# A two-layer decoder on eight cores: another order of service, with 120 in place of 101 unread products on TensorE

## The diff under test

The five strings of `ORDERS` are replaced; no function changes. PE's string has 120 in place of 101 entries `2`, so `keep_busy` issues 19 products more. All other pieces of work are the same, in another mixture of the two groups and, on SP, ACT and POOL, of the loading and splitting of the weights.

```diff
--- before.py
+++ after.py
@@ -84,23 +84,23 @@
 
 ORDERS = {
     "SP":
-        "220022211200221120220122212222000000111100010101011111",
+        "222200121222002112200222112222000000111100100100111111",
     "PE":
-        "2222222222222222222222022222220010200100101001110112202210122122222122212202222022202202222210222200"
-        "1122222100001100000001020211110111000001001110100010000000100000001000000000000000000000000000000000"
-        "0000111100011001110000011111111011111111110111100011111111111111111011111101011011111011111111010100"
-        "0001001110000020000122201122122221110111111110111010211100012222000010000000010222122222121022221100"
-        "100100111111111101000100010011111001101111111121211",
+        "2222222222220222222200102221101000201110122012012212201022222212222122222222202222202220222010222221"
+        "0012222010000001000010120121110111000001001111000001000001000011111001100111001110000000000000111111"
+        "0000000000000000000000000000000111001111111110111111100011111111111111110111111001111111110111100022"
+        "2010001110000000022200100221210212222221110111110011011110010111001000000010002222022221022212221222"
+        "120000110100011110011111111001000010202111112211122221122111121122211",
     "ACT":
-        "0000100222121010112021021211220220001222200110122221101000000000110000000000000011101010111111010011"
-        "11111101110110000011100011111110100010010100110101011000011011111111",
+        "0001022100112211002211202012212202202201000022122111101000000001010111101010000110000000000111101100"
+        "11111111011100001011000101111110000100101010001110011010001111111111",
     "POOL":
-        "0100222200110222211122222222200222000101000000000000000001010110111011111111111111111100110001100001"
-        "011111",
+        "0122002211220002112122222222222200000101000011011010000110000000000101111111111111111100110001001000"
+        "111111",
     "DVE":
-        "2000000100101110011001101111100001111000000000110000010110110100010000000000000000000111011011001110"
-        "1010111100011111111001110101111111110101100000000110110010111101111110000010110010000001111101101000"
-        "100111111010110111111",
+        "2000110000100111111000011011100001111000000000110000010110101100100111110101010000011100000000000000"
+        "1001101111100011111111001101111011111110000000001101010001011111111100100000011101000000011111001010"
+        "011001110111111111111",
 }
```

## The program it belongs to

```python
x = _layernorm(x + _L0_attn_ref(x, ...))             # linear attention, squared q and k
x = _layernorm(x + _L0_xattn_ref(x, ctx, ctx, ...))  # softmax over 128 context rows, 16 heads of 8
x = _layernorm(x + _L0_ffn_ref(x, ...))              # shared + 7 experts of width 352, top 1
x = _layernorm(x + _L1_attn_ref(x, ...))             # softmax, causal window of 64, 16 heads
x = _layernorm(x + _L1_xattn_ref(x, ctx, ...))       # softmax over the context, 16 heads
x = _layernorm(x + _L1_ffn_ref(x, ...))              # shared + 8 experts of width 64, top 2
# an expert:  y = (silu(x @ w_gate) * (x @ w_up)) @ w_down, weighted by the router
```

## The kernel as it stood

| | |
|---|---|
| time, median of 3 runs | 229.22 us (227.06 to 231.66) |
| profiled execution: time | 226.9 us |
| its slowest core's span (core 5) | 225.1 us |
| spans of the cores 0 to 7 | 223.1, 214.4, 217.3, 215.2, 220.5, 225.1, 224.5, 218.6 us |
| mean granted clock of the cores 0 to 7 | 0.940, 0.988, 0.978, 0.989, 0.963, 0.940, 0.942, 0.963 |
| PE, DVE, ACT, POOL busy (core 5) | 204.2, 132.1, 94.8, 85.3 us |
| the chain that ended last, by engine | PE 63%, DVE 13%, POOL 6%, DMA 5%, ACT 5% |
| granted clock of core 5, 40 slices | 9 in all slices but 32 to 36 (5, 5, 5, 5, 8) and the last (7) |

### Its profile

The page is one execution under the profiler, slowest core; times in us unless marked ns, Lnnn a source line. Parts: engine busy times, 40 slices in busy tenths (PEclk is TensorE's granted clock), DMA queues, the critical chain, the costliest instruction groups (busy, mean ns, idle before and its releaser), DMA issues.

```text
span 225.1 us, 5404 instructions; the slowest of 8 cores (214.4 to 225.1 us)
## 1 busy us (share of the span) xinstructions
PE 204.2 (91%) x2137; PEld 159.2 (71%) x2137; DVE 132.1 (59%) x373; ACT 94.8 (42%) x248; POOL 85.3 (38%) x118
## 2 busy tenths in 40 slices
PE   7988869999999999999999997999986999999870
PEld 2456434586899999999889685458755468898750
DVE  0268537745786458686495457745816724367963
ACT  2077604577535556455434531152450036226320
POOL 9409874265456665665625201000100001005261
PEclk9999999999999999999999999999999555589997
DMA  5804686651011300001300004200112000000000
GB/s 121 263 36 151 172 182 182 179 151 41 3 49 47 111 3 0 0 4 38 106 0 6 0 3 165 94 28 3 48 34 70 0 3 3 0 3 0 3 23 23
DMA packets 10249, 13.21 MB, mean 59 GB/s; under 512 B 1584, under 2 KB 7664, under 8 KB 10224
## 3 DMA queue, kind: packets, MB, share of 16 engines
q1 hardware_dynamic: 10224, 12.87, 19.9%
HBM read 7.78 MB, written 0.26 MB: 36 GB/s over the span
## 4 chain that ended last, share of the span: by engine, by line
PE 63%; DVE 13%; POOL 6%; DMA 5%; ACT 5%; issue 4%; SPq 1%; DVEq 0%; POOLq 0%; ACTq 0%
PE pair L757 9%; PE pair L736 8%; PE pair L585 6%; PE pair L430 6%; PE pair L548 5%; PE pair L432 5%; PE pair L431 5%; PE pair L596 5%; PE pair L599 4%; POOL rstd L883 2%; POOL w_lo L946 2%; DVE work L1154 2%; DMA q_stack<-parts 2%; DMA q_stack<-maxT 2%; PE pair L581 2%
## 5 line engine op out<-in xcount | busy, mean ns | idle before, releaser
L927 POOL TENSOR_TENSOR work<-work 128x256 f32<-128x256 f32 (+1 forms) x56 | 41.1, 734 | 45.4 <-DVE work L1154 36.2
L430 PE MATMUL pair<-xT_hi,w_lo 128*128 128x256 f32 (+1 forms) x116 | 38.7, 334 | 0.4 <-DVE work L1154 0.4
L839 ACT ACTIVATE work<-pair 128x256 f32<-128x256 f32 (+1 forms) x58 | 22.2, 383 | 38.2 <-PE pair L432 37.7
L883 POOL TENSOR_TENSOR rstd<-var,half 128x1 f32<-128x1 f32 (+1 forms) x20 | 11.8, 591 | 68.4 <-DVE var L990 56.7
L1058 DVE TENSOR_REDUCE row_max<-pair 128x8 f32<-128x1024 f32 x24 | 28.7, 1220 | 11.3 <-PE pair L548 11.3
L1154 DVE SCALAR_TENSOR_TENSOR work<-work,pair 128x256 f32<-128x256 f32 (+1 forms) x58 | 23.8, 415 | 18.2 <-ACT work L840 17.9
L757 PE MATMUL pair<-busy 128*128 128x512 bf16 x101 | 32.2, 445 | 1.3 <-POOL half L876 1.3
L432 PE MATMUL pair<-xT_lo,w_hi 128*128 128x256 f32 (+1 forms) x116 | 33.2, 286 | 0.0
L431 PE MATMUL pair<-xT_hi,w_hi 128*128 128x256 f32 (+1 forms) x116 | 33.2, 286 | 0.0
L818 ACT ACTIVATE work<-pair 128x1024 f32<-128x1024 f32 (+1 forms) x30 | 24.7, 851 | 16.9 <-PE pair L585 16.8
L736 PE MATMUL pair<-plain,work 128*128 128x128 f32 (+1 forms) x192 | 29.0, 276 | 0.3 <-POOL work L927 0.3
(11 more groups left out here) (143 smaller groups left out, 301.2 us busy)
## 6 DMA issues: line engine op xcount, KB each, us to landing
raw<-in_split SPq DMA_DIRECT2D x8, 352.0 KB, 5.7
k_stack<-parts SPq DMA_DIRECT2D x18, 128.0 KB, 2.1
q_stack<-parts SPq DMA_DIRECT2D x18, 128.0 KB, 2.1
plain<-in_plain SPq DMA_DIRECT2D x3, 384.0 KB, 3.7
plain<-in_plain SPq DMA_DIRECT2D x2, 320.0 KB, 4.8
raw<-in_split SPq DMA_DIRECT2D x2, 320.0 KB, 4.8
plain<-in_plain SPq DMA_DIRECT2D x2, 256.0 KB, 2.7
plain<-in_plain SPq DMA_DIRECT2D x1, 392.0 KB, 3.9
```

The source lines that it names most:

```text
L430: mm(out, wl, hi, start=True, stop=False)
L927: po.tensor_tensor(g.hidden_of(s, u)[0:n, :], g.gate[0:n, i, :], g.up[0:n, i, :], ALU.mult).then_inc(s.hid.sem, 1)
```

## Expected

The prediction took the slowest of eight cores, set by PE's granted clock, as the bound: 229.2 us less 10.7 us for the fall plus 1.5 us for fillers gives 220.0 us, range 214.5 to 230.0 us.

## Timing with the edit

Faster: a run takes 5.4% less time than it did.

| | before | after |
|---|---|---|
| time, median of 4 runs | 228.14 us (226.83 to 231.66) | 215.82 us (215.20 to 219.88) |
| ratio of the times, 95% interval | | 0.946 (0.932 to 0.959) |
| profiled execution: time | 226.9 us | 215.33 us |
| its slowest core's span | 225.1 us (core 5) | 213.5 us (core 6) |
| spans of all cores | 214.4 to 225.1 us | 211.8 to 213.5 us |

The forecast was 220.0 us within 214.5 to 230.0 us. The loading stage has 71 in both kernels. The stages between, up to the last attention, have 16 after the change and 10 before it, the pieces behind them 0 and 5, the late block 18 and 13, the last experts stage 14 and 2.

A forecast was written before the change was run, and what follows sets the result against it.

The forecast's parts named there:

- the thin stretch at 165 to 173 us: Ahead of the late fall: PE thinly used on seven of eight cores; five fell in or right behind it.
- more unread products would hold the clock: Last experts and attention stages: 19 added products, where they fill PE's waits, should hold the clock on more cores.
- the new order of the other work: Changed order of the engines other than PE: taken as nothing either way.
- The products in the last experts stage: Some 14 of the 19 added products were placed there, about 5 in the last attention stages.
- The cost of 1.5 us: Path cost of 19 fillers: at most 6.1 us of PE time, most in waits for DVE or POOL.
- the one for the fall: Gap of 10.7 us between cores 1 and 5, nearly all put down to the late clock fall; subtracted whole.
- the floor of 216 us: Untouched core's 214.4 us plus 1.8 us between span and time: about 216 us.
- The count of 29 products against 128: At 185 to 190 us core 5, at clock 0.50, gets 29 products done against 128.
- The way to the other side: One core falls in the loading stage and late, fillers at half clock: 234.9 us; slower by over 2%: chance 0.20.

## Afterwards

### Why the time fell as forecast, and further

**The main cause.** The kernel before ran at its lower clock for long stretches on some of its eight cores, and the slowest core sets the time. In the profiled execution of before, core 5 had a mean granted clock of 0.940 over 225.1 us, and PE's level was 0.50 from 174 to 198 us; after the change the slowest core had 0.991 over 213.5 us, and no core fell between 30 us and PE's last microseconds. Span x (1 - clock) is an upper estimate of what the lower clock cost a core: 225.1 x 0.060 - 213.5 x 0.009 = 11.6 us, and the two spans differ by 11.6 us. The path itself is hardly shorter. Span times mean clock, an estimate of the span at full clock, is 211.4 and 211.7 us before (median of the cores, on two chips) and 211.1 us after. In two executions of the kernel before, cores that kept their clock (0.992 to 0.995) needed 212.3 to 214.2 us; those of the changed kernel (0.992 to 0.999) needed 211.5 to 213.1 us. The Trainium skill, in its page "TensorE: Matmul & The Clock Gate", section "HAM oscillation — how this bites in real kernels", prices a stretch at the lower clock at its length times (1 - 1.2/2.4). This case agrees: before the change core 5 spent 23.9 us at 0.50 from 174 us on and core 1 3.4 us in the loading stage; half of the difference is 10.2 us, and their spans differ by 10.7 us.

**That the thin stretch at 165 to 173 us let the clock fall** was right. Filling its two waits (0.99 us for the transfer of the keys, 2.02 us for that of the queries) with 14 unread products and changing nothing else took the falls at 166 to 174 us from five of eight cores to none. But the kernel then took 223.7 us, only 3.4 us less than without them, since cores fell at other places, at 32, 139 and 182 to 189 us. So the stretch was one of several places in the old order where the clock falls. Which core falls where differs between executions, and 217.2 us was measured for the same kernel too.

**That more unread products would hold the clock** was half of it. This step named 19 additional products (they are 18) and took the new order of the other work as nothing either way. The two were measured apart. With the new order and the old 101 products at the old places the kernel took 220.4 us, with the old order and the new 119 at the new places 222.5 us, beside 227.1 us before; with both it takes 215.8 us. The order, taken as nothing, was worth 6.6 us by itself, and the products with their new places 4.6 us. That a forecast built on the number of products came out in the right direction is in part luck: 12 of the 18 stand where they did nothing, and what the order gave was not in the sum.

The order shortens PE's longest wait ahead of the late fall from 2.02 us to 0.76 us (both with a fall behind it, the second with the 18 products of the late block left out). The products fill what is left: without those 18 (they stand at about 165 to 176 us) the new order too leaves PE 1.40 us busy of 2.5 us at 167.5 to 170 us, every core falls for 14 to 24 us, and the time is 223.3 us. In the loading stage there are 71 products in both kernels, and only their places differ. With the old places put back there alone, cores fell for up to 14 us at 35 us and the time was 218.3 us (216.4 to 223.8 us) against 215.8 us (215.2 to 219.9 us); the falls are seen, a gain in time from the new places is not shown.

**The products in the last experts stage**, which the forecast counted among those that help (14, 12 more than before), did next to nothing. With these 12 taken out four cores fall at 200 us, and the time is 216.2 us against 215.8 us, for so near to the end there is little left to slow.

**The cost of 1.5 us** was taken for all the new products, as most were to stand in waits of PE. The tail's twelve cost nothing that shows; the late block's 18 (13 of them there before) up to 3.6 us, an estimate from spans and clocks: 221.5 x 0.939 = 208.0 us without them, 213.5 x 0.991 = 211.6 us with them. Against the kernel before nothing of it can be seen, for cores that kept their clock are no slower than they were. On the old order the same products are not free: span times mean clock rises from 211.7 to 213.9 us.

**The size.** Forecast 220.0 us, measured 215.8 us. The term that was too small is the one for the fall: 10.7 us, the gap between the slowest and the fastest core of one execution, subtracted from a median of 229.2 us. But that execution had taken 226.9 us; executions of the kernel before that took 230.8 and 231.6 us had a slowest core of 229.1 and 229.8 us at a clock of 0.913 and 0.911. The fastest core plus the 1.8 us between span and time, which the prediction gave as the floor of 216 us, was the better anchor: 229.2 - 216.2 = 13.0 us, 2.3 us more than was taken. With the 1.5 us of cost that did not come this is 3.8 of the 4.2 us missed.

**The count of 29 products against 128** at 185 to 190 us, read as the work of the lower clock, compares different work: core 1 was at 112 short products with weights of 128x32, core 5 had not come to them. The same product, 128x128 by 128x256, took 415 ns on core 5 and 280 ns on core 1. The sum did not use the count.

**The way to the other side** (thin stretches stay or move, a core falls twice, 234.9 us) did not come in the changed kernel, but its mechanism was seen elsewhere: in the kernel before with only the two late waits filled, one core fell at 32 us and again at 189 us and needed 222.5 us.

**Left open**: why the clock falls on one core and not on its neighbour with as thin a stretch (before, at 170 to 172.5 us, 0.87 us busy on core 1 without a fall, 1.15 us on core 5 with one); why a fall lasts 3.4 us in one case and 23.9 us in another; and what set off the falls at 182 to 189 us in the kernel before with its two late waits filled, one of them behind 5 us that the trace shows 4.56 us busy. Nor was it tried which of the five strings the gain of the new order comes from: all five were exchanged together.

### What to carry to other kernels

Look at span and granted clock of every core before anything else: where cores with equal work differ, span x (1 - clock) says what the falls are worth, and the fastest core says where the kernel ends without them. Look for stretches of a few microseconds in which PE is half busy, in every stage and on every core, for with one filled the falls came at others here; try another order of the real work as well as unread products, since each alone gave a part of the gain here (6.6 and 4.6 us) and both together 11.2 us. Where the forecast starts from the median of the executions, take the gain from that median too, down to the span of a core that keeps its clock, and not from the gap inside one profiled execution. Unread products in the last stage gained nothing here.

### What had not been expected of the hardware

The clock fell without a long wait. The longest wait of PE ahead of core 5's fall was 2.02 us, between products, and in the changed kernel without its late block core 6 fell at 170.6 us for 23.9 us with no wait above 0.76 us in the 7 us before it. In the changed kernel cores 0 and 1 were both busy 1.19 us of the 2.5 us before 25 us; core 0 then fell and core 1 did not.

A fall lasted long after its cause: before the change, core 5's PE was busy 5.00 us of every 5 from 180 us on, and the clock stayed at 0.50 until 198 us. The falls had lengths from 3.4 to 23.9 us, and the thinner stretch did not bring the longer fall: without the late block core 0 was busy 1.14 and 1.30 us of each 2.5 us from 167.5 us on and fell for 13.7 us, core 6 1.40 and 1.67 us, and fell for 23.9 us. The long ones make the difference: by the 10.7 us that 20.5 us more at half clock went with, 24 us cost a core about 12 us and 3 us about 1.5 us, an estimate.
